# One image's normalization moved to VectorE, its rearranging transfers split over two queues, and the hand-laid order of all engines changed

## The chip, the cores and the metric

The kernel runs on the 8 cores of one Trainium2 chip. The metric is the time on the device, in microseconds, of the slowest core. Each core takes 4 of the 32 images and works alone. Within a core five engines run side by side, each through its own list of instructions: TensorE (PE), VectorE (DVE), ScalarE (ACT), GpSimd (POOL) and SyncE (SP), which here only issues DMA transfers. ScalarE can issue DMA transfers too, from its own queue. They meet only through semaphores.

## The reference

Four stages follow each other on an image tensor of 32 x 32 x 32 x 64. Cut to what matters here, the first one, a shifted-window attention block:

```
h = roll(layernorm(x))                      # 'blocks', from here
win = window_partition(h, 8)                # 16 windows of 64 tokens per image
q, k, v = split(win @ qkv_w + qkv_b)        # 4 heads of 16
attn = softmax(q @ k.T * 16**-0.5 + rpb + mask)
x = x + unroll(window_reverse((attn @ v) @ proj_w + proj_b))
x = x + gelu(layernorm(x) @ fc1_w + fc1_b) @ fc2_w + fc2_b
```

Then come a gated product with row sums ('blocks' as well), an attention over all 1,024 tokens of an image (`attend`), a routed mixture of 32 small experts (`pool`, whose weights are read and converted in 12 pieces while the earlier stages run), an attention with projections (`qkv`) and a mixture of 8 linear experts of which 2 are taken per token (`route`).

## The kernel before

Products are made in 16-bit parts: a float32 tensor is cut into a high half (a copy in float16) and a low half (what remains), and products are summed over the parts. So each product needs its operand normalized, cut on ScalarE (`cut_high`, line 117), subtracted (`cut_low`, line 125), turned on TensorE, and copied from PSUM (`take_turned`, line 150).

The order of the work is written out by hand: `ORDER` has, for each engine, a list of entries `stage: step image part`. `build` walks the list of each engine and emits the instructions of each entry. The lists of TensorE, VectorE, ScalarE, GpSimd and SyncE have 429, 383, 330, 132 and 17 entries. An engine never passes an instruction that waits, so everything behind it on its list waits too.

The entries of the first image's way through `blocks`, by the name `norm image part`:

- `norm 0 0` on VectorE: sum and centring (lines 79, 85); on ScalarE: square (92). `norm 0 1`: sum of squares on VectorE (98), reciprocal root on GpSimd (104).
- `norm 0 2`: on GpSimd the product with the root (111), then the low half (125), then the addition of a row to the tokens (699); on ScalarE the high half (117) between the first two.
- `norm 0 3`: the turn on TensorE (160) and VectorE's copy of it (150). `norm 0 4`: the product of queries and keys on TensorE (397, 398), its high half on ScalarE (620), its low half on VectorE (526). `norm 0 7`: the values, on TensorE and then on ScalarE (628).
- SyncE then lays queries and keys out by heads with nine transfers, of 128 KB for queries (`bl_qg`, 473) and 64 KB for keys (`bl_km`, 478): two query and four key transfers from the high half, one and two from the low half. Semaphore `laid` counts them.
- `score 0 0` on TensorE waits for all nine; then come `shift`, `turn`, `weigh` and `merge`.

Other entries that stand among these: `setup take j` cuts the j-th group of weights (ScalarE 268, 269; VectorE 320, 321); `pool load c` issues from ScalarE's queue the load of expert piece c (1430) into slot c % 2; `pool weights c` waits for that load on ScalarE, converts the piece (1435), and VectorE or GpSimd subtracts (1291).

## Time and profile before

| | us |
|---|---|
| median of 3 runs | 392.04 |
| lowest and highest of the three | 388.96, 408.2 |
| profiled execution | 390.59 |
| its span, slowest core (core 5) | 388.8 |
| spans of the eight cores | 384.9 to 388.8 |
| busy in the span: PE, DVE, ACT, POOL | 300.1, 299.0, 280.4, 240.8 |

The span runs from the first to the last instruction of one core; all rows below are of core 5 in that one execution, in microseconds from the start of its span. About 1.8 us of the execution lie outside the span. The stages overlap: `blocks` lasts to about 160 us, `attend` to about 230, `qkv` from about 240 to 350, `route` to the end.

### The profile page before, as it was taken

What the parts mean: (1) busy time and instruction counts of PE and PEld (TensorE: products, weight loads), DVE (VectorE), ACT (ScalarE), POOL (GpSimd) and SP (SyncE); (2) the same over time, 40 slices, a digit from 0 to 9 for tenths busy, and PEclk for the clock granted to TensorE, in tenths of its full rate; (3) what the DMA queues carried; (4) which work ended last, traced back from release to release, by engine and by line L of the source; (5) the groups of instructions that cost most, each with busy time, mean ns of one, the idle gap of its engine ahead of it and who ended that gap; (6) DMA issues with size and microseconds to landing.
All of it is one profiled execution on the core that took longest, in us unless ns stands there. A gap on an engine that the chain in (4) does not pass through costs nothing.

```text
span 388.8 us, 10354 instructions; the slowest of 8 cores (384.9 to 388.8 us)
## 1 busy us (share of the span) xinstructions
PE 300.1 (77%) x4296; PEld 217.5 (56%) x4296; DVE 299.0 (77%) x567; ACT 280.4 (72%) x463; POOL 240.8 (62%) x193
## 2 busy tenths in 40 slices
PE   2359888687774568898999984669999999986661
PEld 1136555354543434685876872248987888982310
DVE  6667994879768266868369897899898898779896
ACT  2345876979585387968598943538898888968983
POOL 7652362161966959657386314225479999997974
PEclk9986996999997699999899995989999999999997
DMA  5655323101100120102010100001000000000001
GB/s 141 141 116 110 106 60 74 45 19 56 58 2 2 24 59 2 29 2 81 2 29 2 30 17 0 23 7 42 3 3 15 3 16 3 2 4 0 30 27 54
DMA packets 7977, 13.97 MB, mean 36 GB/s; under 512 B 1940, under 2 KB 3289, under 8 KB 7930
## 3 DMA queue, kind: packets, MB, share of 16 engines
q1 hardware_dynamic: 5900, 8.54, 9.3%
q10 hardware_dynamic: 2030, 4.76, 4.5%
q8 instruction: 34, 0.56, 0.6%
q14 instruction: 13, 0.11, 0.1%
HBM read 6.74 MB, written 1.05 MB: 20 GB/s over the span
## 4 chain that ended last, share of the span: by engine, by line
PE 44%; DVE 21%; ACT 12%; POOL 10%; issue 7%; DMA 4%; ACTq 1%; SPq 0%; DVEq 0%
PE banks L1155 3%; PE banks L1859 3%; PE banks L1861 3%; POOL work_rstd L104 3%; PE banks L139 2%; PE banks L1832 2%; ACT f_mixed_s L2116 2%; POOL work_hl L125 2%; PE banks L835 2%; DMA su_bias_f<-in_rpb_dram 2%; PE banks L816 2%; DVE work_xT L150 2%; PE banks L1874 1%; POOL a_prl L1761 1%; PE banks L1878 1%
## 5 line engine op out<-in xcount | busy, mean ns | idle before, releaser
L1761 POOL TENSOR_TENSOR a_prl<-a_pr,a_prh 128x896 f16<-128x896 f32 x32 | 60.6, 1912 | 25.8 <-ACT a_prh L1742 25.5
L104 POOL TENSOR_TENSOR work_rstd<-work_ss,nhalf 128x8 f32<-128x8 f32 x28 | 49.2, 1757 | 41.5 <-DVE work_ss L98 41.5
L1688 DVE TENSOR_REDUCE a_nmax<-banks 128x1 f16<-128x1024 f32 x32 | 39.1, 1221 | 2.2 <-PE banks L1832 1.2
L1085 ACT ACTIVATE a_ex<-banks,shift 128x1024 f32<-128x1024 f32 x32 | 34.7, 1108 | 6.2 <-PE banks L1142 5.9
L1737 ACT ACTIVATE a_pr<-banks 128x1024 f32<-128x1024 f32 x32 | 32.3, 1022 | 7.0 <-PE banks L1861 6.2
L125 POOL TENSOR_TENSOR work_hl<-work_xn,work_hl 128x504 f16<-128x504 f32 (+1 forms) x18 | 21.2, 1176 | 22.9 <-ACT work_hl L117 22.9
L1859 PE MATMUL banks<-a_qx,a_kh 128*128 128x128 f16 x256 | 32.2, 222 | 0.4 <-DVE a_qm L1692 0.4
L1861 PE MATMUL banks<-a_qm,a_kl 128*128 128x128 f16 x256 | 32.2, 222 | 0.0
L92 ACT ACTIVATE work_sq<-held 128x512 f32<-128x512 f32 x28 | 17.6, 629 | 18.6 <-DVE held L85 9.7
L1050 DVE TENSOR_TENSOR a_exl<-a_ex,a_exh 128x1024 f16<-128x1024 f32 x20 | 26.5, 1347 | 5.0 <-ACT a_exh L1092 5.0
L1742 ACT ACTIVATE a_prh<-a_pr 128x896 f16<-128x896 f32 x32 | 29.8, 950 | 0.4
L139 PE MATMUL banks<-half_consts,work_hl 128*128 128x128 f16 x224 | 19.5, 239 | 11.8 <-POOL work_hl L125 7.6
L1141 PE MATMUL banks<-work_xT 128*128 128x512 f16 x64 | 24.5, 383 | 4.2 <-DMA a_xTb<-work_xT 1.7
L1859 PEld LDWEIGHTS banks<-a_qx,a_kh 128*128 128x128 f16 x256 | 25.3, 99 | 3.9 <-DVE a_qm L1692 2.8
L1861 PEld LDWEIGHTS banks<-a_qm,a_kl 128*128 128x128 f16 x256 | 25.5, 99 | 0.9 <-issue 0.2
L139 PEld LDWEIGHTS banks<-half_consts,work_hl 128*128 128x128 f16 x224 | 15.5, 108 | 16.9 <-issue 9.5
L1142 PE MATMUL banks<-work_xT,a_xTb 128*128 128x512 f16 x64 | 24.5, 383 | 0.0
L150 DVE COPY work_xT<-banks 128x1024 f16<-128x1024 f16 x24 | 16.4, 685 | 10.4 <-PE banks L139 10.3
L1879 PE MATMUL banks<-a_vl,a_prh 128*128 128x66 f16 x224 | 23.9, 192 | 0.0
L1878 PE MATMUL banks<-a_vh,a_prh 128*128 128x66 f16 x224 | 23.9, 194 | 0.0
L1155 PEld LDWEIGHTS banks<-xn,a_ex 128*128 128x128 f32 x192 | 23.0, 192 | 1.5 <-ACT a_ex L1085 0.5
L111 POOL TENSOR_TENSOR work_xn<-held,work_rstd 128x512 f32<-128x512 f32 x22 | 22.9, 1042 | 1.4
(281 smaller groups left out, 1127.9 us busy)
## 6 DMA issues: line engine op xcount, KB each, us to landing
staged<-in_experts_dram ACTq DMA_DIRECT2D x8, 256.0 KB, 3.8
staged<-in_experts_dram ACTq DMA_DIRECT2D x4, 512.0 KB, 3.6
tokens<-in_x_dram SPq DMA_DIRECT2D x4, 256.0 KB, 7.1
bl_qg<-qk_high SPq DMA_DIRECT2D x8, 128.0 KB, 3.2
bl_km<-qk_high SPq DMA_DIRECT2D x16, 64.0 KB, 2.9
a_xTb<-work_xT SPq DMA_DIRECT2D x8, 128.0 KB, 2.4
out_dram<-tokens SPq DMA_DIRECT2D x4, 256.0 KB, 2.1
bl_qg<-qk_low SPq DMA_DIRECT2D x4, 128.0 KB, 3.3
```

Source lines behind the costliest of these rows:

```text
L104: nc.gpsimd.tensor_tensor(w["rstd"], w["ss"], nhalf, ALU.pow).then_inc(ln["rstd"], 1)
L125: engine.tensor_tensor(w["hl"][:, :, low:low + n], x[:, :, 0:n], w["hl"][:, :, high:high + n], ALU.subtract).then_inc(ln["pair"], 1)
L139: last = nc.tensor.transpose(bank[:, g * P:(g + 1) * P], w["hl"][:, g, 0:2 * C], ident16)
L1085: nc.scalar.activation(exps(at), ps_s[:, m % 2], ACT.Exp, bias=shift[:]).then_inc(exped, 1)
L1155: return nc.tensor.matmul(outs[ha][:, g], e[:, P * g:P * g + P], xn1[ha][:, m], start=m == 0 and g in FRESH[ha], stop=False, skip_group_ch ...
L1688: nc.vector.tensor_reduce(nmax[:, g, C:C + 1], ps_a, AX.X, ALU.max, negate=True).then_inc(maxed, 1)
L1737: nc.scalar.activation(pr[:, g % RING], ps_s[:, g % 2], ACT.Exp).then_inc(exped, 1)
L1742: nc.scalar.activation(prh[:, g % RING], pr[:, g % RING, 0:P * SPLIT], ACT.Copy).then_inc(high, 1)
L1761: nc.gpsimd.tensor_tensor(prl[:, r], pr[:, r, 0:P * SPLIT], prh[:, r], ALU.subtract).then_inc(low, 1)
L1859: nc.tensor.matmul(out, kh[h][:, keys], qx[h][:, queries], start=True, stop=False, skip_group_check=True)
L1861: last = nc.tensor.matmul(out, kl[h][:, keys], qm[h][:, queries], start=False, stop=True, skip_group_check=True)
L1878: nc.tensor.matmul(out, high_j, vh[h][:, j], start=False, stop=False, skip_group_check=True)
```

## The change

Four things are changed in the code, and the order.

1. For image 0 alone, the product with the root and the low half run on VectorE, as new parts `norm 0 2` and `norm 0 5` of its list. GpSimd keeps the addition of the row, which moves behind its steps for image 1 and `norm 2 1`.
2. For image 0 alone, the nine transfers come from two queues: SyncE issues the four key transfers of the high half and one of the low half, ScalarE the two query transfers of the high half (`lay 0 0`) and one query and one key transfer of the low half (`lay 0 1`).
3. The second group of weights is fed into bank 3 in place of bank 1, and the first product of queries and keys waits for one group of weights instead of two.
4. The lists of all engines are laid in another order. Some 190 of the 1,291 entries have to be moved to come from one order to the other.

```diff
-    FED_BANKS = (0, 1, 2, 6, 7, 6)
+    FED_BANKS = (0, 3, 2, 6, 7, 6)
...
+    def lay_queries(engine, p, src, parts):
+
+        for part in parts:
+            engine.dma_start(qg[2 * HD * part:2 * HD * part + 2 * HD, p], src[0:C, :]).then_inc(laid, 16)
+
+    def lay_keys(engine, p, src, parts, pairs):
+
+        for a in pairs:
+            rows = C + 2 * HD * a
+            for part in parts:
+                to = 2 * HD * part + HD * a
+                engine.dma_start(km[to:to + HD, p, :, a, :], src[rows:rows + 2 * HD, :]).then_inc(laid, 16)
...
         def lay_image(n, p):
             sp.wait_ge(high_taken, n + 1)
-            lay(n, p, high, (0, 2), (0, 1))
+            if not first(n):
+                lay_queries(sp, p, high, (0, 2))
+            lay_keys(sp, p, high, (0, 1), (0, 1))
             sp.wait_ge(low_taken, n + 1)
-            lay(n, p, low, (1,), (2,))
+            if not first(n):
+                lay_queries(sp, p, low, (1,))
+            lay_keys(sp, p, low, (2,), (0,) if first(n) else (0, 1))
...
+            if step == 2 and first(n):
+                norm_apply(nc, ln1, n + 1, wn)
+            if step == 5 and first(n):
+                cut_low(nc, ln1, n + 1, wn, wn["xn"], n=C - 1)
...
+        def lay(n, low_half):
+            if low_half:
+                act.wait_ge(low_taken, n + 1)
+                lay_queries(act, n % 2, low, (1,))
+                lay_keys(act, n % 2, low, (2,), (1,))
+            else:
+                act.wait_ge(high_taken, n + 1)
+                lay_queries(act, n % 2, high, (0, 2))
...
                 if first(n):
-                    pe.wait_ge(net.weights_cut, 2)
+                    pe.wait_ge(net.weights_cut, 1)
```

The order, up to the first scores (each engine's list, before and after):

```diff
 tensor
         blocks: norm 0 3, norm 0 4, norm 0 7, norm 1 3
         setup: feed 2
-        blocks: norm 1 4, score 0 0, score 0 1, shift 0 0, turn 0 0, score 0 2, shift 0 1, norm 1 7, turn 0 1
+        blocks: score 0 0, norm 1 4, score 0 1, shift 0 0, shift 0 1, score 0 2, turn 0 0, norm 1 7, shift 0 2
 vector
-        blocks: norm 0 1
-        setup: bias, take 0, take 1
-        blocks: norm 1 0, norm 0 3, norm 1 1
-        setup: join
-        blocks: norm 0 4, norm 2 0, norm 2 1, norm 1 3
+        blocks: norm 0 1, norm 0 2
+        setup: take 0
+        blocks: norm 0 5, norm 1 0, norm 1 1
+        setup: take 1
+        blocks: norm 0 3
+        setup: bias, join
+        blocks: norm 0 4, norm 2 0
         pool: weights 0
+        blocks: norm 2 1, norm 1 3
 scalar
         setup: take 0, take 1
+        blocks: norm 0 2
+        pool: load 1
+        blocks: norm 1 0, norm 0 4
         pool: load 0
-        blocks: norm 0 2, norm 1 0, norm 0 4
+        blocks: norm 1 2, lay 0 0
         pool: weights 0
-        blocks: norm 1 2, norm 2 0
-        setup: more
-        blocks: norm 0 7
-        pool: load 1
+        blocks: norm 2 0, lay 0 1, norm 0 7
+        pool: load 2
         setup: take 2
         blocks: norm 1 4
```

Of the rest, the two places of which the prediction speaks, on TensorE and ScalarE near 66 us and on VectorE near 350 us:

```diff
-        blocks: wide 0 3, wide 0 4, wide 0 5, norm 3 7, merge 1 0, merge 1 1, wide 0 6, wide 0 7, score 2 0, score 2 1
+        blocks: wide 0 3, wide 0 4, wide 0 5, merge 1 0, norm 3 7, wide 0 6, merge 1 1, score 2 0, wide 0 7, score 2 1
...
-        blocks: turn 1 2, turn 1 3, wide 0 2, norm 3 4, windows 1 1, wide 0 3, wide 0 4, norm 3 7, wide 0 5, wide 0 6
+        blocks: turn 1 2, turn 1 3, wide 0 2, norm 3 4, windows 1 1, wide 0 3, wide 0 4, wide 0 5, norm 3 7, wide 0 6
...
-        route: gate 0 8, gate 0 9, gate 0 10, gate 0 11
+        route: gate 0 9, gate 0 10, gate 0 11, gate 0 12
         qkv: final 3 3
-        route: gate 0 12, gate 0 13, gate 0 14, gate 0 15
+        route: gate 0 13, gate 0 14, gate 0 15, gate 0 16
         pool: totals
-        route: gate 0 16, mix 0 0, mix 0 2, norm 3 1, mix 0 4, mix 0 6, gate 0 17, mix 1 0, mix 0 8, mix 1 2, mix 1 4
+        route: norm 3 1, gate 0 17, mix 0 0, mix 0 2, mix 0 4, mix 0 6, mix 1 0, mix 0 8, mix 1 2, mix 1 4, mix 1 6
```

## Rows read from the trace of the kernel before

**Rows 1.** The page's chain that ended last: its share by engine.

```profile
PE 44%; DVE 21%; ACT 12%; POOL 10%; issue 7%; DMA 4%; ACTq 1%; SPq 0%; DVEq 0%
```

**Rows 2.** Busy time by stretch: PE, PEld, DVE, ACT, POOL; granted clock, DMA share.

```profile
100.00:150.00 50.00, 31.40 (x448) 21.47 (x449) 32.07 (x54) 33.55 (x52) 37.58 (x29) 0.90 0.10 28
...
290.00:350.00 60.00, 58.12 (x1058) 49.95 (x1056) 49.93 (x106) 50.94 (x64) 57.79 (x35) 1.00 0.03 7
```

**Rows 3.** VectorE in order of time: start, us, engine, line, operation.

```profile
12.53 0.42 DVE L320 TENSOR_TENSOR wb<-banks,wa 64x256 f16<-64x256 f32 x1
...
13.42 0.16 DVE L324 COPY hid_bias<-banks 128x2 f32<-128x2 f32 x1
...
14.32 0.69 DVE L85 SCALAR_TENSOR_TENSOR held<-work_sum,tokens 128x512 f32<-128x512 f32 x1
14.93 0.68 DVE L150 COPY work_xT<-banks 128x1024 f16<-128x1024 f16 x1
...
18.65 1.23 DVE L526 SCALAR_TENSOR_TENSOR qk_low<-banks,qk_high 128x1024 f16<-128x1024 f32 x1 [1.30 <-ACT qk_high L620]
```

**Rows 4.** GpSimd in order of time, the first image.

```profile
8.36 1.66 POOL L104 TENSOR_TENSOR work_rstd<-work_ss,nhalf 128x8 f32<-128x8 f32 x1 [1.59 <-DVE work_ss L98]
10.10 1.04 POOL L111 TENSOR_TENSOR work_xn<-held,work_rstd 128x512 f32<-128x512 f32 x1
11.87 1.14 POOL L125 TENSOR_TENSOR work_hl<-work_xn,work_hl 128x504 f16<-128x504 f32 x1 [0.73 <-ACT work_hl L117]
```

**Rows 5.** ScalarE in order of time.

```profile
11.17 0.62 ACT L117 ACTIVATE work_hl<-work_xn 128x504 f16<-128x504 f32 x1 [0.20 <-POOL work_xn L111]
15.04 0.63 ACT L92 ACTIVATE work_sq<-held 128x512 f32<-128x512 f32 x1 [3.25 <-DVE held L85]
17.59 1.02 ACT L620 ACTIVATE qk_high<-banks 128x1024 f16<-128x1024 f32 x1 [1.92 <-PE banks L398]
```

**Rows 6.** VectorE near 236 us: product and low half of these shapes.

```profile
236.17 0.69 DVE L111 TENSOR_TENSOR work_xn<-held,work_rstd 128x512 f32<-128x512 f32 x1 [1.12 <-POOL work_rstd L104]
...
237.55 0.73 DVE L125 TENSOR_TENSOR work_hl<-work_xn,work_hl 128x504 f16<-128x504 f32 x1
```

**Rows 7.** TensorE in order of time, 13 to 29 us.

```profile
15.67 0.61 PE L397 MATMUL banks<-work_xT,wa 128*128 128x512 f16 x1 [1.49 <-DVE work_xT L150]
...
16.92 0.63 PE L398 MATMUL banks<-work_xT,wb 128*128 128x512 f16 x1
...
24.04 0.38 PE L397 MATMUL banks<-work_xT,wa 128*128 128x512 f16 x1 [0.40 <-ACT bl_vf L628]
...
24.69 0.38 PE L398 MATMUL banks<-work_xT,wb 128*128 128x512 f16 x1
28.32 0.58 PE L790 MATMUL banks<-bias_pair,half_consts 128*128 128x512 f16 x1 [3.25 <-issue]
```

**Rows 8.** SyncE's queue in order of time: issues.

```profile
19.98 2.83 SPq L478 DMA_DIRECT2D bl_km<-qk_high  x4
...
23.48 1.21 SPq L478 DMA_DIRECT2D bl_km<-qk_low  x2
```

**Rows 9.** DMA issues of three stretches: 10 to 11, 19.9 to 22.85, 22.85 to 25 us; last, us to landing.

```profile
staged<-in_experts_dram ACTq DMA_DIRECT2D x1, 256.0 KB, 7.6
...
bl_km<-qk_high SPq DMA_DIRECT2D x4, 64.0 KB, 2.8
...
staged<-in_experts_dram ACTq DMA_DIRECT2D x1, 256.0 KB, 4.9
bl_km<-qk_low SPq DMA_DIRECT2D x2, 64.0 KB, 4.2
```

**Rows 10.** TensorE alone: busy time, granted clock, DMA share, GB/s.

```profile
29.00:33.00 4.00, 3.31 (x23) 0.50 0.82 160
```

**Rows 11.** ScalarE at image 3's values.

```profile
67.48 1.28 ACT L628 ACTIVATE bl_vf<-banks 64x512 f32<-64x512 f32 x3 [1.31 <-issue]
```

**Rows 12.** VectorE at the last quarter of the `qkv` attention.

```profile
350.24 0.17 DVE L1698 RECIPROCAL a_rinv<-banks 128x2 f32<-128x2 f32 x1 [1.14 <-PE banks L1880]
```

More of the change, by code:

```diff
@@ L683, in last @@
                 norm_square(nc, ln3, ln3["centred"], n + 1, wl)
-        return {"norm": norm, "shift": shift, "turn": turn_p, "windows": windows, "wide": wide, "gate": gate,
+        return {"norm": norm, "lay": lay, "shift": shift, "turn": turn_p, "windows": windows, "wide": wide, "gate": gate,
                 "last": last}
@@ L2225 @@
[L2225 to L2227 removed]
+        blocks: wide 3 8, gate 2 7, gate 2 8
+        attend: score 0 2, score 0 3
+        blocks: gate 3 0, gate 3 1, gate 3 2
         attend: score 0 4
[L2229 to L2230 removed]
+        blocks: gate 3 3, gate 3 4
+        attend: near 1 4, score 0 5, score 0 6
         blocks: gate 3 7
@@ L2464 @@
         blocks: gate 2 3, wide 3 6, wide 3 7, gate 2 6
-        attend: exp 0 0
-        pool: load 10
+        attend: exp 0 0, exp 0 1
+        blocks: wide 3 9
         attend: near 1 2
-        blocks: wide 3 9
-        attend: exp 0 1
+        pool: weights 10
+        attend: high 0 1
         blocks: last 2 0
```

325 lines of the change are left out of this document (157 added, 168 removed).

## Prediction

> **What bounds the kernel now.** I read the page's chain first. It is shared out over every engine, the matmuls having less than half of it and plain issue time 7% [rows 1]: no single engine is the bound, and a gain in one place reaches the end only where the chain runs at that moment. The table by stretch says where room is left [rows 2]. From 290 to 350 us the matmuls are busy for 58.12 of 60 us and GpSimd for 57.79: no order of steps makes that stretch shorter. From 100 to 150 us no engine is busy for more than 37.58 of 50 us: room is there, but it consists of dependences.
>
> Then I followed the first image. After the column product of the second image, TensorE starts nothing from 25.1 us until the first score at 28.32 us [rows 7]. That score waits for all nine transfers of the first image's queries and keys. SyncE issues them one after another, the last ones in the row that begins at 23.48 and ends at 24.69 us [rows 8], and they land 4.2 us after their issue began [rows 9]: 24.1 + 4.2 = 28.3. So the change aims at a place that is on the path: the chain to this gate.
>
> **The base.** The sum is made against the profiled execution, 390.6 us (span 388.8). The median shown is 392.0 of three runs that lie far apart, with 389.0 as the lowest; I take 390.6 for "no change". A measurement of this kernel can tell about 2%, 7.8 us.
>
> **Part 1, the product and the low half on VectorE.** The reciprocal root ends at 10.02 us [rows 4]. Before, GpSimd's product took 1.04 and its low half 1.14 us [rows 4], and the turn on TensorE began at 13.16 (8 transposes, 1.0 us). On VectorE the same two forms take 0.69 and 0.73 us [rows 6]. The product would end at 10.75; ScalarE, which still copies weights until 10.97, makes the high half (0.62 [rows 5]) by 11.6; the low half ends at 12.4, the turn at 13.5. That is 0.65 us earlier. GpSimd waits meanwhile for the second image, so nothing is queued behind.
>
> **Part 2, what VectorE does before it takes the turned image.** In the new order the sum and centring of image 1, its sum of squares, and the second weight take stand ahead of the copy that takes the turned image 0. By rows: sum and centring 2 x 0.69 [rows 3] from 12.4 to 13.8; ScalarE's square 0.63 [rows 5] to 14.5, for which VectorE waits; sum of squares (the length of the sum) to 15.2; the take of weights, three instructions from 12.53 to 13.58 in the old trace, 1.05 us [rows 3], to 16.25; then the copy, 0.68 us [rows 3], to 16.9. Before, it ended at 15.61. So 0.65 us won is turned into 1.3 us lost. The product of queries and keys, 1.88 us from 15.67 to 17.55 [rows 7], now runs 17.0 to 18.9, ScalarE's high half (1.02 [rows 5]) to 19.9, VectorE's low half (1.23 [rows 3]) to 21.2. The bank moved for the second feed and the shorter wait of this product cost nothing: it waits for the copy anyway.
>
> **Part 3, two queues.** SyncE keeps five of nine issues: four high keys in 2.83 us [rows 8], 19.9 to 22.7, and one low key to 23.3. ScalarE's queue gets two high queries behind the high half of image 1, then, behind two other steps, one low query and one low key, at 0.6 us each (1.21 for two [rows 8]). These two other steps decide. The first piece of expert weights is no longer loaded at 10.21 us; its load is now issued when the high half starts, at 18.9, and its conversion on ScalarE (as `weights 0`) stands ahead of `norm 2 0` and `lay 0 1`. A load beside the lay transfers took 4.9 us to land [rows 9]: 18.9 + 4.9 = 23.8. Conversion 1.04 us, so `lay 0 1` begins at 24.9 (behind the start of the square of image 2) and its last issue at 25.5. Queued behind it on ScalarE is the taking of V, about 26.5 at its end, in time for the gate. A lay transfer took 4.2 us beside a load and 2.8 without one [rows 9]; the load has landed by then, so I take 2.8: the gate opens at 28.4 instead of 28.3. Bounds: if the load lands in 2.8 us, ScalarE waits instead for image 2's centring (21.2 + 2 x 0.69 = 22.6), the last issue starts at 23.2, and the gate opens at 26.1; with 4.9 and 4.2 it opens at 29.7.
>
> The Trainium skill speaks against the point of two queues: by "DMA: Bandwidth & Descriptors", section "Issuing engines are not separate DMA queues", transfers from SP and ACT run on the same 16 engines and only issue time is saved. The trace agrees so far as it can: the same kind of key transfer took 2.8 us in one crowd and 4.2 in another [rows 9].
>
> **Part 4, the product of image 1 behind the gate.** Before, TensorE made it in its idle time, 24.04 to 25.07 [rows 7]. Now it stands behind the first score, and the second score and all softmax steps behind it. Its cost was covered and is now on the path: 1.88 us at the pace of 15.67 to 17.55, or 1.03 at that of 24.04. In the stretch from 29 to 33 us the granted clock was 0.50 [rows 10], which is 1.2 GHz, after 3.25 us without a matmul, and this idle time comes again; so I take 1.88. Together with the gate: +0.1 + 1.9 = +2.0 us, bounds -2.2 + 1.03 = -1.2 and +1.4 + 1.9 = +3.3. TensorE is on the chain for most of the next 20 us, and I see no slack that takes it up.
>
> **Part 5, the rest of the order.** Some 190 of the 1,291 entries of the lists must be moved to get from one order to the other, nearly all past one to four neighbours that were ready at about the same time. I cost these at nothing, with a bound of 3 us either way: a bad or good swap opens or closes a gap like the two below (1.31 and 1.14 us [rows 11, 12]), and two or three of them may not cancel. Two moves I can price. At 66 us ScalarE stood 1.31 us for image 3's V [rows 11]; now the second gelu quarter goes first and fills it, while V becomes late next: -0.6, bounds 0 and -1.3. At 349 us VectorE waited 1.14 us for the last weigh [rows 12]; one gate instruction of 0.25 us now runs in it, and image 3's sum of squares leaves earlier for GpSimd: -0.3, bounds 0 and -1.1. In the full stretch ahead of it [rows 2] swaps change nothing.
>
> **Sum.** +2.0 - 0.6 - 0.3 = +1.1: 391.7 us. All bounds together: 390.6 - 1.2 - 1.3 - 1.1 - 3 = 384.0, and 390.6 + 3.3 + 3 = 396.9.
>
> **Rivals.**
> A, the gate opens early: the load lands in 2.8 us, the image 1 product runs at 1.03 us, both priced moves give all they can, and the other swaps win 1.0. 390.6 - 1.2 - 1.3 - 1.1 - 1.0 = 386.0. For it: the order as a whole puts each engine's steps by when their inputs come. Against: the load is at 4.9 in the one row that lies in this crowd.
> B, the load is late: the load issued at 10.21 took 7.6 us in a crowded stretch [rows 9]. With 7.6 here it lands at 26.5, the last issue begins at 28.2, and with 4.2 for the transfer the gate opens at 32.4: +4.1, +1.9 for the product, so 396.6, slower. It decides from a landing above 4.9 us, since each microsecond beyond goes straight to the gate. Against: the input tensors that made that crowd have landed by 18.9 us.
> C, the transfers are the limit, not their issue, and the front is carried by later slack: the gate stays at 28.3, the product of image 1 is regained before 60 us. 390.6 within 1 us.
> By the rule of the skill quoted above, this is the outcome for the two queues alone.
>
> **How the numbers follow.** Forecast 0.38 (389 to 394.5), A 0.25, B 0.12, C 0.17, and 0.08 for a sum of swaps that no row shows, half on each side and beyond 2%. Range 385.0 to 397.0: it holds the forecast, C, B's time and all but the far end of A. Faster by over 2% means below 384.2: half of the 0.08 and a part of A, 0.09. Slower, above 399.9: the other half and the far end of B, 0.07. Within 2%: 0.84.
>
> **What the new trace would show.** Part 1: VectorE's product at about 10.1 and the turn at about 12.5 us. Part 2: the copy of the turned image at about 16.3. Part 3: the conversion of the first expert piece preceded by idle time that its load ends, and the last lay issue at about 25.5 on ScalarE. Part 4: the first score near 28.4 and 1 to 2 us of image 1's product behind it, the second score near 31.5 instead of 29.4. I am wrong if the conversion starts without a wait, if the first score starts before 27, or if the stretch from 60 to 290 us changes by more than 3 us by itself.

## The result and the profile after

The changed kernel is slower: 395.87 us median (395.24 to 396.8, 4 runs) against 391.88 us (388.96 to 408.2, 4 runs) for the kernel before on the same chip. The ratio is 1.0138, 95% interval 1.0104 to 1.0172. The forecast was 391.7 us, +1.1 us on its base; the time lies inside the range given (385.0 to 397.0) and the loss is well above the forecast. All ratios here are formed without the slow executions that come now and then (the 408.2 us is one), in which the cores of one die show a lower granted clock, while medians, lowest and highest are of all executions.

The profiled execution took 396.22 us; its slowest core, core 5, spans 394.4 us against 388.8 before. First the chain of the page, which answers to [rows 1]:

```profile
PE 44%; DVE 22%; ACT 15%; issue 6%; POOL 6%; DMA 5%; ACTq 1%; SPq 0%; DVEq 0%
```

TensorE's share is the same; ScalarE has 3 points more of the chain and GpSimd 4 less. No engine has become the bound. Next the table by stretch, the columns of [rows 2]:

```profile
100.00:150.00 50.00, 34.23 (x484) 23.01 (x482) 31.35 (x52) 33.41 (x52) 36.87 (x29) 0.89 0.10 28
290.00:350.00 60.00, 59.45 (x1076) 51.23 (x1072) 51.87 (x102) 53.47 (x67) 57.95 (x36) 1.00 0.03 7
```

The full stretch stays full, at 59.45 of 60 us. By the table further down, all that was lost was lost before it.

**The front.** VectorE in order of time (start, us, engine, line, operation, and in brackets the idle time before it and what ended it), against [rows 3]:

```profile
10.57 0.69 DVE L111 TENSOR_TENSOR work_xn<-held,work_rstd 128x512 f32<-128x512 f32 x1 [1.85 <-POOL work_rstd L104]
...
12.17 0.69 DVE L125 TENSOR_TENSOR work_hl<-work_xn,work_hl 128x504 f16<-128x504 f32 x1 [0.27 <-ACT work_hl L117]
...
16.56 0.68 DVE L150 COPY work_xT<-banks 128x1024 f16<-128x1024 f16 x1
...
20.29 1.23 DVE L538 SCALAR_TENSOR_TENSOR qk_low<-banks,qk_high 128x1024 f16<-128x1024 f32 x1 [0.90 <-ACT qk_high L632]
...
22.14 1.61 DVE L85 SCALAR_TENSOR_TENSOR held<-work_sum,tokens 128x512 f32<-128x512 f32 x1
```

ScalarE and its queue (ACTq rows are DMA issues):

```profile
14.21 0.63 ACT L92 ACTIVATE work_sq<-held 128x512 f32<-128x512 f32 x1 [2.07 <-DVE held L85]
19.23 1.02 ACT L632 ACTIVATE qk_high<-banks 128x1024 f16<-128x1024 f32 x1 [4.39 <-PE banks L398]
19.23 0.47 ACTq L1451 DMA_DIRECT2D staged<-in_experts_dram  x1
...
20.28 1.29 ACTq L473 DMA_DIRECT2D bl_qg<-qk_high  x2
23.67 1.06 ACT L1456 ACTIVATE w<-staged 64x1024 f16<-64x1024 f32 x1 [2.91 <-DMA staged<-in_experts_dram]
23.79 0.55 ACTq L473 DMA_DIRECT2D bl_qg<-qk_low  x1
24.38 0.62 ACTq L481 DMA_DIRECT2D bl_km<-qk_low  x1
```

SyncE's queue, against [rows 8]:

```profile
20.28 2.94 SPq L481 DMA_DIRECT2D bl_km<-qk_high  x4
23.26 0.57 SPq L481 DMA_DIRECT2D bl_km<-qk_low  x1
```

TensorE, against [rows 7]:

```profile
17.30 0.61 PE L397 MATMUL banks<-work_xT,wa 128*128 128x512 f16 x1 [3.29 <-DVE work_xT L150]
...
28.12 0.59 PE L811 MATMUL banks<-bias_pair,half_consts 128*128 128x512 f16 x1 [2.37 <-issue]
...
29.21 0.61 PE L397 MATMUL banks<-work_xT,wa 128*128 128x512 f16 x1
29.61 0.63 PE L398 MATMUL banks<-work_xT,wb 128*128 128x512 f16 x1
...
30.89 0.63 PE L811 MATMUL banks<-bias_pair,half_consts 128*128 128x512 f16 x1
...
33.32 0.39 PE L811 MATMUL banks<-bias_pair,half_consts 128*128 128x512 f16 x1
```

This is the front nearly as worked out: the copy ends at 17.24 (15.61 before), the conversion of the first piece of expert weights waits for its load, the gate opens at 28.12 (28.32 before), and image 1's product stands behind the first score, 29.21 to 31.09. The second score comes at 30.89 (29.41 before). One thing differs: `lay 0 1` is issued at 23.79, while the conversion is still running. Its place on the list is behind the conversion and the square of image 2, and it leaves as soon as what these two wait for is there: the landing of the weights' load and the end of image 2's centring, 23.65 and 23.75 here. On all eight cores it leaves within 0.05 us of the later of the two, and on six of them that is the centring.

**160 to 170 us.** This is what the prediction didn't see. The chain of waits of the kernel after, from 155 to 172 us (start, us, what):

```profile
159.75 1.12 POOL work_hl L125
...
160.91 0.63 PE banks L139 x8
...
161.57 1.30 DVE work_xT L150 x2
...
162.89 0.46 SPq L1033
...
163.39 4.27 DMA a_xTb<-work_xT
...
167.71 0.61 PE banks L1162
```

The copy of two turned images on VectorE (x2) is `gate 3 7` and, behind it, `attend: near 1 4`. TensorE had turned the second image of the triangle attention by 158.34, but VectorE's copy of it stood behind `gate 3 7`, which waits for GpSimd's normalization of another image. SyncE's transfer is issued only then, at 162.89 (155.69 before), it takes 4.27 us, and the first score of the second image starts at 167.71 (159.59 before). ScalarE's exponential of that score:

```profile
169.47 1.11 ACT L1106 ACTIVATE a_ex<-banks,shift 128x1024 f32<-128x1024 f32 x1 [2.56 <-PE banks L1163]
```

It ran at 164.30 before, directly behind the step ahead of it. The same places in the kernel before, VectorE's copies of `near 1 4` and of `gate 3 7`, SyncE's transfer, and the first score of the second image:

```profile
154.99 0.68 DVE L150 COPY work_xT<-banks 128x1024 f16<-128x1024 f16 x1
...
158.36 0.69 DVE L150 COPY work_xT<-banks 128x1024 f16<-128x1024 f16 x1 [0.16 <-PE banks L139]
```

```profile
155.69 1.09 SPq L1012 DMA_DIRECT2D a_xTb<-work_xT  x2
```

```profile
159.59 0.38 PE L1141 MATMUL banks<-work_xT 128*128 128x512 f16 x1
```

The first score of the second image waits for this transfer on all eight cores of the kernel after, for 0.51 to 1.76 us, and on none of the kernel before.

**Where the time went, core by core.** The profile has eight cores, and the start-up differs between them and from run to run by more than a microsecond: the first sum of squares on VectorE ends between 7.9 and 9.4 us in the profile of before. So I count every step from the end of that sum, the last point ahead of any change, and take for each kernel the median over the eight cores of the difference to the same core of the kernel before. The columns follow the kernel's way: `turn 0 3` is the last turn of the first image's attention in `blocks`, `gate 3 8` the last step of `blocks` on VectorE, exponential 1 0 and `sums 1` the first exponential and the sums of the second image of `attend`, `final 0 0` the first finished rows of `qkv`. In us:

| kernel | first score starts | `turn 0 3` ends | `gate 3 8` ends | exponential 1 0 starts | `sums 1` ends | `final 0 0` ends | last product ends |
|---|---|---|---|---|---|---|---|
| after | -0.1 | +0.3 | +0.8 | +2.4 | +2.6 | +3.3 | +3.2 |
| after_again | -0.1 | +0.2 | +2.0 | +3.4 | +3.6 | +5.6 | +5.5 |
| front_new_rest_old | +0.1 | +0.2 | +1.3 | +1.3 | +0.7 | +1.7 | +1.8 |
| front_old_rest_new | -0.2 | -0.3 | +0.1 | +1.5 | +1.8 | +3.3 | +3.1 |
| near_back | +0.2 | +0.1 | +0.3 | +0.3 | +0.5 | +1.2 | +1.1 |
| attend_back | +0.5 | +1.0 | +1.4 | +1.4 | +1.2 | +1.2 | +1.0 |
| near_late | 0.0 | 0.0 | -0.3 | +5.6 | +4.3 | +4.5 | +4.5 |
| product_ahead | +0.6 | -0.6 | +0.4 | +0.4 | +0.5 | +1.1 | +1.0 |
| copy_early | -2.1 | -1.9 | -0.5 | -0.5 | -0.5 | +0.1 | +0.2 |
| lay_early | -0.4 | +0.3 | +1.5 | +1.5 | +1.5 | +2.2 | +2.2 |
| all_mended | -2.1 | -2.2 | -1.9 | -1.9 | -1.7 | -1.0 | -1.2 |
| mended_to_60 | -2.2 | -2.7 | -0.3 | -0.3 | -0.1 | -0.1 | -0.1 |
| mended_to_210 | -2.0 | -2.4 | -0.8 | -0.8 | -0.5 | +0.4 | +0.4 |
| loads_back | -2.3 | -3.9 | -2.2 | -2.2 | -2.0 | -2.0 | -2.0 |
| loads_ahead | -2.4 | -2.0 | -1.9 | -1.9 | -1.8 | -1.7 | -1.7 |
| quick_front | -2.3 | -3.7 | -2.8 | -2.8 | -2.9 | -2.5 | -2.4 |
| low_first | -1.4 | -2.1 | -2.0 | -2.0 | -2.4 | -2.3 | -2.2 |
| quick_one_queue | -1.0 | -1.3 | -1.5 | -1.5 | -1.9 | -1.4 | -1.4 |
| two_queues_only | -1.0 | -1.9 | -0.4 | -0.3 | -1.9 | -1.2 | -1.2 |

A row is one profiled execution. The two rows of the changed kernel differ by less than 0.1 us at the gate, by 1.2 at `gate 3 8` and by 2.3 at the end, and a row of another kernel is no surer than that. The metric is the slowest core's time over many runs, so verdicts go by the ratios below and the table says only where.

### The profile page after: what moved, and what is told of

It reads as the page before. It is cut to its first block, busy times and chain, and to the rows that moved or that the text cites. A ratio compares the mean times of both kernels' runs of the same rounds, so it can differ in the third digit from the quotient of the medians.

```text
span 394.4 us, 10354 instructions; the slowest of 8 cores (387.8 to 394.4 us)
## 1 busy us (share of the span) xinstructions
PE 304.9 (77%) x4296; PEld 218.0 (55%) x4296; DVE 303.4 (77%) x569; ACT 280.4 (71%) x463; POOL 240.0 (61%) x191
## 4 chain that ended last, share of the span: by engine, by line
PE 44%; DVE 22%; ACT 15%; issue 6%; POOL 6%; DMA 5%; ACTq 1%; SPq 0%; DVEq 0%
PE banks L1880 3%; PE banks L1882 3%; PE banks L1176 3%; PE banks L1853 3%; DVE a_nmax L1709 2%; POOL work_rstd L104 2%; ACT f_mixed_s L2137 2%; DMA staged<-in_experts_dram 2%; PE banks L139 2%; ACT a_ex L1106 2%; PE banks L856 2%; POOL work_hl L125 2%; DMA a_xTb<-work_xT 2%; PE banks L1162 2%; DVE a_exl L1071 2%
## 5 line engine op out<-in xcount | busy, mean ns | idle before, releaser
L125 POOL TENSOR_TENSOR work_hl<-work_xn,work_hl 128x504 f16<-128x504 f32 (+1 forms) x17 | 20.2, 1191 | 24.9 <-ACT work_hl L117 24.9
L1176 PE MATMUL banks<-xn,a_ex 128*128 128x65 f32 x192 | 23.6, 275 | 0.9 <-DVE tokens L605 0.9
L1901 PE MATMUL banks<-a_vh,a_prl 128*128 128x66 f16 x224 | 23.8, 192 | 0.0
```

What stands on the lines that cost most here:

```text
L1176: return nc.tensor.matmul(outs[ha][:, g], e[:, P * g:P * g + P], xn1[ha][:, m], start=m == 0 and g in FRESH[ha], stop=False, skip_group_ch ...
```

## The experiments

All ratios are to the kernel before on the same chip, with 95% intervals. Not all kernels ran on the same chip, so two of them are compared by their ratios.

| kernel | ratio | interval | median us |
|---|---|---|---|
| after | 1.0138 | 1.0104 to 1.0172 | 395.87 |
| after_again | 1.0130 | 1.0081 to 1.0180 | 396.29 |
| front_new_rest_old | 1.0057 | 1.0033 to 1.0081 | 392.70 |
| front_old_rest_new | 1.0101 | 1.0070 to 1.0133 | 395.31 |
| near_back | 1.0058 | 1.0026 to 1.0089 | 393.08 |
| attend_back | 1.0035 | 1.0005 to 1.0064 | 391.56 |
| near_late | 1.0120 | 1.0096 to 1.0145 | 395.57 |
| product_ahead | 1.0037 | 1.0013 to 1.0061 | 392.17 |
| quick_front | 0.9919 | 0.9890 to 0.9948 | 387.61 |
| quick_one_queue | 0.9958 | 0.9935 to 0.9981 | 389.57 |
| two_queues_only | 0.9978 | 0.9953 to 1.0002 | 389.87 |
| copy_early | 1.0010 | 0.9985 to 1.0035 | 390.51 |
| lay_early | 1.0032 | 1.0011 to 1.0054 | 391.64 |
| all_mended | 0.9992 | 0.9962 to 1.0022 | 390.88 |
| mended_to_60 | 1.0023 | 0.9993 to 1.0052 | 391.80 |
| mended_to_210 | 1.0004 | 0.9976 to 1.0031 | 390.76 |
| low_first | 0.9941 | 0.9916 to 0.9965 | 389.01 |
| loads_back | 0.9990 | 0.9954 to 1.0025 | 390.74 |
| loads_ahead | 0.9949 | 0.9920 to 0.9979 | 388.40 |

### First: which stretch

**front_new_rest_old** has the changed kernel's code and its order up to about 150 us, and the old order after it:

```
 "tensor": new order through `blocks: wide 3 3`, then the order of before
 "vector": new order through `blocks: wide 3 4`, then the order of before
 "scalar": new order through `blocks: wide 3 5`, then the order of before
```

> Theory 1 (the loss sits in the new order of the attend stage, where the turn of the second image of the triangle attention comes later and all that follows on every core loses 1.8 us): with the old order from 150 us on, only what the front and the blocks lose remains, +0.5 to +1.0 us, ratio to the kernel before 1.001 to 1.003. Rival (the front loses it: the second image's product behind the first score delays everything, and the later stages only pass it on): +3 to +4 us, ratio 1.008 to 1.010.

Measured 1.0057: about 2.2 us, more than the 0.5 to 1.0 of theory 1, less than the rival's 3 to 4.

**front_old_rest_new** is its mirror: the kernel before up to the same steps, then the new order.

> The whole kernel before up to 150 us, with GpSimd making the product and SyncE all nine transfers, and the new order after that. Theory 1: +2.3 to +3 us, ratio 1.006 to 1.008, with the columns of the attend stage 1.8 us late against the kernel before. Rival (the front loses it): within 0.5 us of the kernel before.

Measured 1.0101, 3.9 us. The two halves add up to 1.58%, as the change as a whole costs 1.38%. So the new order loses in both. The larger part lies behind 150 us, where nothing of the first image's new path can reach it.

**near_back** puts one step of that part back:

```
 "tensor":
-        blocks: gate 3 3, gate 3 4
-        attend: near 1 4, score 0 5, score 0 6
+        attend: near 1 4
+        blocks: gate 3 3, gate 3 4
+        attend: score 0 5, score 0 6
 "vector":
-        attend: far 2 0
-        blocks: gate 3 7
-        attend: near 1 4
+        attend: near 1 4, far 2 0
+        blocks: gate 3 7
```

> One step of the new order put back: the turn of the second image of the triangle attention ahead of gate 3 3 on TensorE, its copy ahead of far 2 0 on VectorE. Theory 1: its transfer lands 5 to 7 us earlier, ScalarE's first exponential of the second image waits no longer (2.56 us in the kernel after), and the time falls by about 1.8 us against the kernel after: ratio to before 1.009. Rival (the turn is only where the waiting shows, the loss is in the new mix of scores and weighs on TensorE): no more than 0.4 us, ratio 1.013.

Measured 1.0058, down from 1.0138: 0.80%, 3.1 us, more than forecast. TensorE's first score of the second image waits on none of the eight cores any more, and on core 5 ScalarE's exponential starts at 162.72 after 0.59 us of idle time. Two rows of near_back, core 5, SyncE and ScalarE:

```profile
154.78 1.09 SPq L1033 DMA_DIRECT2D a_xTb<-work_xT  x2
...
162.72 1.11 ACT L1106 ACTIVATE a_ex<-banks,shift 128x1024 f32<-128x1024 f32 x1 [0.59 <-PE banks L1163]
```

**attend_back** has the whole of the attend stage, 155 to 205 us, in the old order, the rest new.

> The new order, but with the attend stage from 155 to 205 us as in the kernel before. Theory 1 in its wide form (the loss is anywhere in that stage's new order): ratio 1.008 to 1.009, the same as with the one step alone if that step is all of it. Rival (loss elsewhere): 1.013.

Measured 1.0035. Its interval overlaps that of near_back: beyond the one step, the new mix of scores and weighs costs nothing that these runs can tell.

### Second: the one step alone, and the idea alone

**near_late** is the counter-test: the kernel before with this step moved late, nothing else.

```
 "tensor":
-        attend: near 1 4
         blocks: gate 3 3
@@
-        attend: score 0 5, score 0 6
+        attend: near 1 4, score 0 5, score 0 6
 "vector":
-        attend: near 1 4, far 2 0
-        blocks: gate 3 7, gate 3 8
+        attend: far 2 0
+        blocks: gate 3 7
+        attend: near 1 4
+        blocks: gate 3 8
```

> The kernel before with one step moved: the turn of the second image of the triangle attention behind gate 3 4 on TensorE, its copy behind gate 3 7 on VectorE, as in the new order. Theory 1 (this step alone costs what the attend stage loses): +1.5 to +2.0 us, ratio 1.004 to 1.005, the first score of the second image 4 to 6 us late. Rival (it hurts only together with the new mix of scores and weighs): within 0.4 us.

Measured 1.0120, 4.7 us: this one step alone costs nearly as much as the whole change. Two to three times the forecast, and the rows of near_late, core 5, say why. TensorE:

```profile
161.44 0.46 PE L1141 MATMUL banks<-work_xT 128*128 128x512 f16 x1 [2.84 <-DMA a_xTb<-work_xT]
...
162.98 3.08 PE L1155 MATMUL banks<-xn,a_ex 128*128 128x65 f32 x14
```

ScalarE:

```profile
169.13 2.12 ACT L1085 ACTIVATE a_ex<-banks,shift 128x1024 f32<-128x1024 f32 x2 [6.00 <-PE banks L1184]
```

TensorE by stretch (PE, PEld, DVE, ACT and POOL busy, granted clock, DMA share, GB/s):

```profile
156.00:160.00 4.00, 2.05 (x28) 1.28 (x28) 3.59 (x6) 4.00 (x5) 3.04 (x2) 1.00 0.09 20
160.00:164.00 4.00, 2.56 (x10) 1.76 (x10) 3.96 (x6) 3.14 (x4) 1.65 (x1) 0.70 0.19 45
164.00:168.00 4.00, 4.00 (x18) 3.07 (x18) 3.00 (x3) 0.00 (x0) 0.00 (x0) 0.50 0.00 0
```

In the old order the weighs of the first image stand behind the first score of the second. TensorE waits 2.84 us, its granted clock falls to 0.50 (1.2 GHz), the weighs run at little more than half pace (the 14 matmuls of `weigh 0 0` take 3.08 us, against 1.75 in the kernel before), and ScalarE, whose exponential waits for the weigh that frees its buffer, stands for 6.00 us. The new order has these weighs ahead of the score, where they fill TensorE's wait. That would explain why taking the late copy out of the new order gives 3.1 us, and putting it into the old one costs 4.7; no run moves the weighs alone.

**product_ahead** is near_back with `norm 1 4` ahead of `score 0 0` on TensorE again.

> The kernel near_back with the column product of the second image ahead of the first score again. Theory 2 (what the front loses is that product in the path, 1.5 us at the second score, of which 0.3 to 1 us reaches the end): the second score comes where it came before, and the ratio falls from 1.0058 to about 1.004. Rival (the slack after the second score takes it up anyway): the same ratio as near_back within 0.001.

Measured 1.0037 against 1.0058: the sign of theory 2, but the intervals overlap widely, so it is not settled at the end. In the front the profiles of the two kernels tell more. With the product behind the first score (near_back) the second score is 1.3 us later at the median core, `turn 0 3` 0.7, and the last product of image 0's feed-forward part (`wide 0 8`, some 64 us behind the first sum of squares) 1.3; at `gate 3 8` the two are level. The four transposes of `turn 0 0` take 0.66 us on all eight cores of near_back and 1.11 on six of the eight of product_ahead.

**quick_front** keeps the change's idea and leaves its order. VectorE's product and low half and the two queues, in the order of before, with these front steps (and GpSimd's `norm 0 2` behind `norm 2 1`, as in the change):

```
 "vector":
-        blocks: norm 0 1
-        setup: bias, take 0, take 1
-        blocks: norm 1 0, norm 0 3, norm 1 1
-        setup: join
+        blocks: norm 0 1, norm 0 2
+        setup: take 0
+        blocks: norm 0 5, norm 1 0, norm 0 3, norm 1 1
+        setup: take 1, bias, join
 "scalar":
-        blocks: norm 0 4
-        pool: weights 0
-        blocks: norm 1 2, norm 2 0
+        blocks: norm 0 4, lay 0 0, norm 1 2, lay 0 1
+        pool: weights 0
+        blocks: norm 2 0
```

> VectorE's product and low half and the two queues alone, in the order of the kernel before, with the copy of the turned image ahead of image 1's sum of squares and of the second weight take, the two lay steps ahead of the first expert weights, load 0 early. By the rows: copy ends near 14.9 instead of 15.6, product of queries and keys near 16.8, last lay issue near 21.3 instead of 24.7, gate near 25.3 instead of 28.3. Theory 3 (the idea is sound, its place in the new order is not): at least 1 us faster than before, ratio 0.995 to 0.997. Rival (the gate opens earlier but the wait for exponentials and for image 1 takes it back): ratio 0.999 to 1.001.

Measured 0.9919, 3.2 us faster than the kernel before, more than theory 3 gave, and the fastest of all. Rows of quick_front, core 5. VectorE:

```profile
13.39 0.69 DVE L150 COPY work_xT<-banks 128x1024 f16<-128x1024 f16 x1
14.05 0.69 DVE L98 TENSOR_REDUCE work_ss<-work_sq 128x8 f32<-128x520 f32 x1
...
18.24 1.22 DVE L538 SCALAR_TENSOR_TENSOR qk_low<-banks,qk_high 128x1024 f16<-128x1024 f32 x1
```

TensorE:

```profile
24.83 0.38 PE L398 MATMUL banks<-work_xT,wb 128*128 128x512 f16 x1
25.05 0.38 PE L811 MATMUL banks<-bias_pair,half_consts 128*128 128x512 f16 x1
...
28.25 0.66 PE L837 MATMUL banks<-idents,bl_att 128*128 128x128 f32 x4 [0.69 <-ACT bl_att L658]
28.74 0.38 PE L811 MATMUL banks<-bias_pair,half_consts 128*128 128x512 f16 x1
```

The first score comes at 25.05, directly behind image 1's product, with no gap between them (3.25 us of idle time before, [rows 7]). And the matmuls run at full pace, 0.38 us each, where the kernel before ran at half [rows 10]; on seven of the eight cores the third score still takes 0.73 us, against 1.20 on all eight before. At the median core 2.3 us are won at the gate and 3.7 by `turn 0 3`. Of the further 1.4 us, `turn 0 0` and the third score account for 0.9 by their pace (0.66 for 1.11 and 0.73 for 1.20 us); the pace is not all of it, for two_queues_only wins 0.9 us over the same stretch with seven of its eight cores still at 1.2 us for the third score.

**quick_one_queue** is the same with all nine transfers on SyncE:

```
-            if not first(n):
-                lay_queries(sp, p, high, (0, 2))
+            lay_queries(sp, p, high, (0, 2))
@@
-            if not first(n):
-                lay_queries(sp, p, low, (1,))
-            lay_keys(sp, p, low, (2,), (0,) if first(n) else (0, 1))
+            lay_queries(sp, p, low, (1,))
+            lay_keys(sp, p, low, (2,), (0, 1))
```

> The same with all nine transfers of the first image issued by SyncE. Theory 3: the issue chain of nine at 0.6 to 0.7 us starts 0.7 us earlier than before and still sets the gate, near 27.6; ratio 0.998 to 0.999, so the second queue is worth 2 us at the gate. Rival (transfers, not issues, are the limit): the gate within 0.5 us of quick_front's.

Measured 0.9958, a larger gain than forecast: the second queue is worth 1.3 us at the gate, not 2. **two_queues_only** is the fourth corner: GpSimd's product and VectorE's order as before, `lay 0 0` and `lay 0 1` on ScalarE as in quick_front.

> The kernel before with the first image's transfers on two queues alone: GpSimd makes product and low half, VectorE's order as before. Against quick_front (0.9919) and quick_one_queue (0.9958) this is the fourth corner. Theory 6 (two gains in one chain add): the last issue near 22 instead of 24.7, gate near 26.3, ratio 0.995 to 0.997. Rival (the transfers themselves are the limit, the second queue saves only their issue and lands no earlier): ratio 0.999 to 1.001.

Measured 0.9978, between theory 6 and its rival, its interval just touching 1. The four corners: 1, 0.9958 with the product on VectorE and the early copy, 0.9978 with the two queues, 0.9919 with both. The gains add (0.42 and 0.22 against 0.81, the surplus of 0.17 being within the intervals); each alone gives 1.0 us at the gate, both 2.3. What the second queue saves is issue time: on core 5 of quick_one_queue SyncE issues from 18.06 to 23.73, 5.7 us; in quick_front both queues are done between 17.11 and 21.17, 4.1 us. The landings take 3.3 to 3.6 us there and 2.8 to 4.0 with one queue. The Trainium skill, "DMA: Bandwidth & Descriptors", section "Issuing engines are not separate DMA queues", says that a second issuing engine saves only issue time; the trace agrees: the landings are no shorter with two queues, and the time is saved on the issues. The Trainium skill calls this time usually small beside the transfer; here nine issues in a row took 5.7 us, more than any landing, and so the second queue alone gave 1.0 us at the gate. That speaks against the reading in rival C, by which the two queues alone would give nothing.

### Third: what the front of the new order loses

All three start from near_back. **copy_early**:

```
 "vector":
-        blocks: norm 0 5, norm 1 0, norm 1 1
-        setup: take 1
-        blocks: norm 0 3
+        blocks: norm 0 5, norm 1 0, norm 0 3, norm 1 1
+        setup: take 1
```

> near_back with one more step put back: VectorE copies the turned first image ahead of the sum of squares of image 1 and of the second weight take. The copy would end near 14.9 us instead of 17.1. Theory 4 (the copy and the lay steps each hold the gate, one behind the other): the last lay issue stays behind the first expert weights, whose load is issued with the high half, now 2.2 us earlier; both move together, the gate opens 2 us earlier, ratio from 1.0058 to about 1.000 to 1.002. Rival (the weights' load sets the last lay issue by itself, or later slack takes it): gate within 0.5 us, ratio 1.004 to 1.006.

Measured 1.0010, down by 0.48% (1.9 us), with the gate 2.1 us earlier than in the kernel before: theory 4 by its numbers. The intervals of the two ratios just overlap, the gate leaves no doubt. The load and the last issues do move together, as these rows of copy_early (core 3, ScalarE) show, against 24.25 for the conversion and 24.25 for the issue on the same core of the kernel after:

```profile
21.56 1.06 ACT L1456 ACTIVATE w<-staged 64x1024 f16<-64x1024 f32 x1 [2.08 <-DMA staged<-in_experts_dram]
22.52 0.55 ACTq L473 DMA_DIRECT2D bl_qg<-qk_low  x1
```

What released the issue here, though, was not the load but image 2's centring, which ended at 22.48; so it was on six of the eight cores. VectorE's early copy moves both, as it brings the low half, the centring and the load forward.

**lay_early**:

```
 "scalar":
+        pool: load 0
         blocks: norm 0 2
@@
-        blocks: norm 1 0, norm 0 4
-        pool: load 0
-        blocks: norm 1 2, lay 0 0
-        pool: weights 0
-        blocks: norm 2 0, lay 0 1, norm 0 7
+        blocks: norm 1 0, norm 0 4, lay 0 0, norm 1 2, lay 0 1
+        pool: weights 0
+        blocks: norm 2 0, norm 0 7
```

> near_back with load 0 at its old place and the two lay steps of ScalarE ahead of the first expert weights. The copy stays at 17.1, the low half ends at 21.4, so the last issue ends near 22.8 instead of 24.9. Theory 4: the gate opens 1 to 2 us earlier, near 26.5 to 27, ratio about 1.002. Rival: ratio 1.004 to 1.006.

Measured 1.0032 against 1.0058, between theory and rival; the intervals overlap, and the gate moved by 0.6 us, not 1 to 2. ScalarE's last issue did go out 2.4 us earlier (21.73 for 24.16 on core 5), but now SyncE's last one decides: issued at 22.55, it lands at 27.27, 0.1 us ahead of the score, and it is SyncE's on all eight cores.

**all_mended** has both, `norm 1 4` ahead of the first score, and `near 1 4` early; `weights 0` on VectorE goes back behind `norm 1 3`.

> The new order with everything named so far put back: the turn of the second image of the attend stage, the early copy, the early lay steps, image 1's product ahead of the first score. Theory 5 (these few places are all that the new order loses; its other 170 moves cost nothing): ratio as quick_front, 0.992 within 0.002. Rival (the other moves lose too): 0.995 or more.

Measured 0.9992. Theory 5 falls: the gate is as early as in quick_front (-2.1 and -2.3), and yet the kernel is 0.73% slower. What the new order still has of its own loses about 2.9 us.

### Fourth: the other moves

**mended_to_60** and **mended_to_210** are all_mended with quick_front's order from `setup: feed 5` (about 60 us) and from `qkv: norm 0 5` (about 210 us) on.

> quick_front's front, the new order up to about 60 us, the old order after it. Theory 7 (the new order loses at several places: about 1 us of the first image's gain between 30 and 60 us, 1 us from 60 to 85, 0.7 us behind 230): ratio 0.994 to 0.996. Rival (all of the loss is behind 60 us): 0.992 as quick_front.

> all_mended with the old order from 210 us on. Theory 7: the 0.7 us that every kernel with the new order loses between the sums of the last image and the first finished rows of the last attention disappears, ratio 0.997 to 0.998. Rival (it is compensated later): 0.999 as all_mended.

Measured 1.0023 and 1.0004, neither told apart from 0.9992. Of the four forecasts only the rival for mended_to_210, no change from all_mended, fits. With only the first 60 us in the new order all of the loss is there, so the cause lies ahead of 60 us. For the qkv stretch theory 7 falls as well: its 0.7 us, which nearly every kernel loses between `sums 1` and `final 0 0` in the table, is lost with the old order there too (+0.9 in mended_to_210).

**low_first** is quick_front with `bias, join` behind `norm 0 4` on VectorE.

> quick_front with VectorE's low half of the queries and keys ahead of the bias and join steps of the set-up, which held it for 0.9 us (it started at 18.07, its input was there at 17.20). By the rows the low half ends at 18.4, the last lay issue goes out about 0.8 us earlier, the gate opens near 24.5: ratio 0.990 to 0.991. Rival (image 1's product, which ends at 25.4, is now the last ahead of the first score): ratio 0.992, unchanged.

Measured 0.9941: no gain. The low half ran earlier, but image 2's centring behind `join` came 1.2 us later (median core, counted from the start-up), and with it ScalarE's square, its taking of V behind that, and image 1's product, which waits for V to be taken (0.9 us later). The gate, which stands behind this product, opened 0.9 us later. That is the limit which the rival named.

**after_again** is the changed kernel unaltered.

> The changed kernel unaltered. All theories: ratio 1.012 to 1.015, the turn of the second image of the attend stage 4 us late at the median core, the exponential behind it 2 us late.

Measured 1.0130, as forecast; the exponential is 3.4 us late at the median core, not 2.

**loads_back** and **loads_ahead**. The rows of mended_to_60, core 3, ScalarE, show one more wait in the front:

```profile
24.82 0.54 ACTq L1451 DMA_DIRECT2D staged<-in_experts_dram  x1
25.40 0.43 ACT L268 ACTIVATE wa<-banks 64x320 f16<-64x320 f32 x1 [2.02 <-DVE w L1312]
```

`pool: load 2` needs the buffer that VectorE's `weights 0` reads until 24.79, and the third weight take stands behind its issue on ScalarE. In quick_front the take comes at 23.47 on that core. VectorE's half of the take and, behind it, its first maximum come later with it, so the softmax chain starts late after an early gate. In the kernel after the gate was too late for this to matter. loads_back takes the two moved loads out of mended_to_60; loads_ahead puts them, alone, into quick_front:

```
 "scalar" (loads_ahead, from quick_front):
         blocks: norm 0 2
+        pool: load 1
@@
         blocks: norm 0 7
-        pool: load 1
+        pool: load 2
         setup: take 2
         blocks: norm 1 4
-        pool: load 2
```

> mended_to_60 with the loads of the second and third piece of expert weights at their old places on ScalarE (behind V and behind the high half of image 1). Theory 8 (the third load waits for a buffer and holds the weight take, which holds VectorE's first maximum and so the softmax chain, by about 1 us): ratio 0.996 to 1.000 instead of 1.0023. Rival (the other moves of TensorE, shift and score ahead of the first turn, lose it): 1.001 or more.

> quick_front with only these two loads moved ahead, as in the new order. Theory 8: ScalarE idle for 2 us ahead of the weight take, VectorE's first maximum 0.8 us later after the first score, ratio 0.995 to 0.996 instead of 0.992. Rival: 0.992 to 0.993.

Measured 0.9990 (from 1.0023) and 0.9949 (from 0.9919): -0.33% and +0.30%. Each pair of intervals overlaps, but both directions agree in size, and in the table `turn 0 3` moves by 1.2 us one way and 1.7 the other. The wait itself in loads_ahead, core 3, and what it does to TensorE. ScalarE:

```profile
25.81 0.43 ACT L268 ACTIVATE wa<-banks 64x320 f16<-64x320 f32 x1 [1.97 <-DVE w L1312]
```

TensorE:

```profile
30.04 1.12 PE L837 MATMUL banks<-idents,bl_att 128*128 128x128 f32 x4 [0.69 <-ACT bl_att L658]
```

Four transposes of `turn 0 0` in 1.12 us, 0.66 in quick_front. On seven of eight cores of loads_ahead the third score takes 1.2 us (half pace), on seven of eight cores of quick_front 0.73. The first maximum comes 0.75 us later behind the first score. I take this wait as the likely cause of about 1.2 us. Between loads_back (0.9990) and quick_front (0.9919) 0.7% remain, though their profiles differ by only 0.4 us at the median core; where this part lies stays open.

## Why the prediction was wrong

By its own steps, at core 5, whose start-up was 0.5 us later than before:

1. **Part 1** (turn 0.65 us earlier): the low half ended at 12.86, the turn began at 13.00; less the start-up 12.5, as forecast, 0.65 us ahead of the kernel before. Right.
2. **Part 2** (copy ends at 16.9): 17.24, less the start-up 16.7. The product of queries and keys, 17.30 to 19.19, right. This step later proved to be the costly one of the front: copy_early takes 1.9 us out.
3. **Part 3** (conversion waits for its load; last lay issue at 25.5, landing in 2.8; gate 28.4): the conversion waited 2.91 us for the load, which took 4.4 us, and the gate opened at 28.12. The gate is right within 0.3 us as it stands and 0.8 less the start-up, but by two errors that nearly cancel. The last issue began at 24.38, for `lay 0 1` doesn't wait for the conversion's 1.04 us, only for its start and for image 2's centring (1.61 us instead of 0.69). And it landed in 3.7 us, not 2.8, though the load had landed by then. Rivals A and B, an early or late load, didn't come about.
4. **Part 4** (+1.88 us on the path, "I see no slack that takes it up"): the size was right at its place, 29.21 to 31.09. The last sentence was too strong. The second score is 1.6 us late at the median core, `turn 0 3` only 0.3 and `wide 0 8` 0.9. Part of this is the pace. Behind the gate TensorE ran at half pace before ([rows 10]: 0.50), `turn 0 0` taking 1.11 and the third score 1.20 us on all eight cores. After, with the product behind the first score, TensorE has no gap there, and `turn 0 0` takes 0.66 on seven of eight cores and the third score 0.74 on six of them. On core 0 the granted clock was 0.50 from 26.8 to 37.0 us before and from 28.3 to 31.7 after. But near_back and product_ahead, which differ by the product's place alone, show that it gives back only some of the cost: 1.3 us at the second score, still 0.7 at `turn 0 3` and 1.3 at `wide 0 8`. The rest of the way back to +0.3 is other moves of the new front, since product_ahead has `turn 0 3` at -0.6 with a gate at +0.6. What the product costs at the end, 0.2% between the two kernels, no run tells from nothing. Rival C had the product of image 1 regained before 60 us; it was so in part, and for no reason that the rival gave.
5. **Part 5** (the other moves at nothing, within 3 us): this is the step that failed. One moved step, `near 1 4` on VectorE behind `gate 3 7`, costs 3.1 us by near_back and 4.7 alone by near_late. It was on the list of moves and was classed with those "past one to four neighbours that were ready at about the same time". It was not: `near 1 4`'s input was in the bank at 151.86 and the copy ran at 154.99, while the copy of `gate 3 7`, which it was moved behind, waited for GpSimd and TensorE until 158.36. The trace of before holds this: 3.4 us of delay and the copy itself, against a transfer issued at 155.69 that takes 2.3 us behind its second issue and a score at 159.59, so about 1 us of slack. The two priced moves went as forecast in place: the wait ahead of image 3's V is 0.60 instead of 1.31 us [rows 11], with the gelu quarter now ahead of it, and no idle time precedes the reciprocal at 350 us [rows 12]. What they are worth at the end no run here tells apart.

ScalarE of the kernel after at image 3's V, and VectorE at that reciprocal:

```profile
70.98 1.28 ACT L640 ACTIVATE bl_vf<-banks 64x512 f32<-64x512 f32 x3 [0.60 <-issue]
```

```profile
350.06 0.16 DVE L1719 RECIPROCAL a_rinv<-banks 128x2 f32<-128x2 f32 x1
```

The sum was +1.1 us; measured were 4.0 us between the medians, 5.4 by the ratio (1.38% of 391.88). The front's 2.2 us (front_new_rest_old) and the 3.1 us of `near 1 4` make 5.3. The forecast's +2.0 for the front is near the first of these, but in part by luck: it was put together from an unchanged gate and a product that stays on the path, and the runs find the largest share in the late copy. The sign named for "wrong" showed itself too, if barely: between `wide 0 8` (64 us behind the first sum of squares, +0.9) and `final 0 0` (262 us, +3.3) the median core lost 2.4 us in one profile of the changed kernel and 4.0 in the other (+1.6 and +5.6).

What the profile after couldn't show and the runs did: the front costs about 2.2 us at the end (front_new_rest_old), although the median core is only 0.3 us late at `turn 0 3`. copy_early takes 1.9 us of it away by bringing the gate forward by 2.1 us. The prediction had the late copy in its Part 2, compared with the gate of before and called an unchanged gate nearly free. Why front_new_rest_old, 0.2 us late at `turn 0 3` in the median core, ends 1.8 us late stays open.

## What to carry to other kernels

When an order is changed, don't price the moves by how far they go in the list; for each step that ends up behind another, look up when its own input was ready and when that of the step ahead of it was, and follow those whose result leaves by a transfer. By these runs, a step with a long tail (copy, issue, landing, product, exponential) must not stand behind one that waits for a slow engine. And when a mechanism for speeding up a chain gives nothing, try it in the old order with the fewest moves: here the same idea gave 0.9919 instead of 1.0138.

## What the runs showed of the hardware

- **A wait on TensorE can cost twice**, once as the gap and once by the pace behind it. near_late's gap of 2.84 us was followed by a stretch of 4 us with a granted clock of 0.50. In the front, where the gap of 3.25 us was closed by work or cut short, `turn 0 0` and the third score took 0.9 us less together.
- **A DMA issue on ScalarE's queue doesn't wait for the activation ahead of it to end**, only for what it waits for: `lay 0 1` left at 23.79, while the conversion ahead of it ran from 23.67 to 24.73 and the square behind the conversion had not begun (24.63).
- **The clock column is not always the pace.** In the kernel after, 29 to 33 us, the matmuls of 512 columns start every 0.43 us, half pace, while the column says 1.00; in the kernel before the same pace stood beside 0.50, and so it does on cores 0, 4 and 7 of the kernel after. The trace of core 5 has no clock record ahead of 32.6 us:

```profile
29.00:33.00 4.00, 3.74 (x21) 1.00 0.02 4
```

The Trainium skill, "TensorE: Matmul & The Clock Gate", section "Seeing it yourself", warns that the recorded clock events can be unreliable on this chip; this row agrees, as the records are missing there. Durations of like instructions are the safer reading.
- **The same transfer takes 2.3 or 4.2 us.** `a_xTb<-work_xT`, two issues of 128 KB, landed 2.3 us after issue in the kernel before and 4.2 in the kernel after, where the new order issues a 512 KB load (4.3 us) 0.45 us ahead of it. The DMA issues from 150 to 170 us of the kernel after:

```profile
staged<-in_experts_dram ACTq DMA_DIRECT2D x1, 512.0 KB, 4.3
a_xTb<-work_xT SPq DMA_DIRECT2D x2, 128.0 KB, 4.2
```

On all eight cores of the kernel after it is 3.9 to 4.9 us beside this load. In both kernels, every such transfer of `attend` without a load on its way took 2.2 to 2.4 us, and the one of the third image in the kernel before, which has a load beside it, took up to 5.2. near_late, without that load, waited only until 161.44 after an issue at 158.53. So the load most likely adds about 1.9 us to a transfer on the path; no run moved the load alone.
